# A fused transformer layer with test-time training: row loads per batch, epsilons on GpSimd, the last residual sum on VectorE, another list of steps

### Which function is being tuned?

```python
def _l2norm(t):
    return t / (jnp.linalg.norm(t, axis=-1, keepdims=True) + 1e-05)

def _newtonschulz5(G):                       # 64x64 matrices, 16 heads
    X = X / (jnp.sqrt(jnp.sum(X * X, axis=(1, 2), keepdims=True)) + 1e-07)
    for a, b, c in NS_COEFFS:                # five sets
        A = X @ X.transpose(0, 2, 1)
        B = b * A + c * (A @ A)
        X = a * X + B @ X
    return X

def step(carry, xi):                         # one chunk of 128 rows
    gate = silu(q @ W0^T); out = (gate * (q @ W2^T)) @ W1^T
    # gradients dw0, dw1, dw2 from k, v, the rates lr0..lr2; momentum M * mean(m)
    dw0 = _newtonschulz5(dw0); dw1 = _newtonschulz5(dw1); dw2 = _newtonschulz5(dw2)
    # W_i <- (W_i + dw_i) / (row norm + 1e-5) * (row norm of the initial W_i)

def attn(x):
    qkv = x @ Wqkv
    # test-time training on silu(qkv), with q and k through _l2norm, step over the chunks,
    # rms norm of out, gain o_norm_g, scale silu(x @ Ws + bs)
    # plus softmax attention of 2 heads of 128 over a window of 128, on qkv itself
    return (ttt_out + attn_out) @ Wo

def ffn(x):
    return gelu(x @ proj1.T + proj1_bias) @ proj2.T + proj2_bias

x = x + layernorm(attn(layernorm(x)))
x = x + layernorm(ffn(layernorm(x)))
```

### What does the change do?

- The rows of a chunk (x_in for the first norm, x1 for the residual sum) are loaded by four transfers of 128 KB, one per batch, in place of one of 512 KB. From the second on each waits on SyncE for the landing of the one before it, other than in rows_in of chunk 1, whose four are issued in a row.
- The additions of epsilon to the norms of q and k (nqe) and of the momentum (fro_e) move from VectorE to GpSimd, behind the power on that engine. In RM one VectorE instruction adds epsilon and multiplies by the reciprocal of the initial row norm, which a new step WR works out once; a reciprocal then gives the factor (three small instructions become two).
- The attention's row bias comes straight from the masked reduction, which now scales by -SCALE and takes the minimum; the small VectorE instruction that made it is gone.
- In the last chunk F2N subtracts the mean before it waits for rstd, and one VectorE instruction then multiplies by rstd and adds x1. GpSimd has no part in it there.
- VectorE sets `ones` first, ahead of its semaphore increments; its other constants become the step CO, and `half` and `neg_half` are set on GpSimd. TensorE runs 7 matmuls on `ones` in place of 8.
- ORDER is another list over the whole kernel. PLAN, the assignment of PSUM banks, is worked out from it.

```diff
 ORDER = steps("""
-    XT.0.0 LN1.0.0 LNX.0.0 LN1.0.1 LN1.0.2 QK.0.0 LN1.0.3 LNX.0.1 XT.0.1 SI.0.0 LNX.0.2 LNX.0.3 VV.0.0 QK.0.1 XT.0.2
-    VV.0.1 NQ.0.0 XT.0.3 SI.0.1 VV.0.2 NQ.0.1 QK.0.2 SI.0.2 QK.0.3 WI.0 NR.0.0 NR.0.1 TR.0.0 LN1.1 VV.0.3 NQ.0.2
-    SI.0.3 NQ.0.3 TR.0.1 LNX.1 NR.0.2 MS.0 NR.0.3 SM.0 TR.0.2 TR.0.3 WX.0.0 WX.0.1 WX.0.2 WN.0 XT.1 KL.0.0 KL.0.1
-    S.0.0 S.0.1 KL.0.2 TR.0.4 TR.0.5 TR.0.6 TR.0.7 KL.0.3 TR.0.8 TR.0.9 SP.0 FE.0.0 FW.0.0 FW.0.1 DH.0 FE.0.1 GB.0.0
-    GB.0.1 EL.0.0 EL.0.1 OE.0 ELB.0.0 PT.0.0 OUT.0.0 OUT.0.1 ELB.0.1 MU.0.0 MU.0.1 MU.0.2 EY.0 OY.0 MR.0.0 MR.0.1
-    QK.1.0 QK.1.1 QK.1.2 DW.0.0 DW.0.1 MR.0.2 VV.1.0 QK.1.3 SS.0.0 SS.0.1 PT.0.1 PV.0.0 S.0.2 S.0.3 CT.0.0 SS.0.2
-    SN.0.0 VV.1.1 VV.1.2 PT.0.2 PT.0.3 SI.1.0 SN.0.1 SN.0.2 PV.0.1 VV.1.3 TX.0.0.0 PV.0.2 PV.0.3 TX.0.0.1 TX.0.0.2
...
-    F1.3.5.0 NT.3.2 F1.3.6.0 NT.3.3 F1.3.7.0 F1.3.0.1 F1.3.1.1 F1.3.2.1 F1.3.3.1 F1.3.4.1 F2.3.0 F1.3.5.1 F1.3.6.1
-    F1.3.7.1 F2N.3.0 F2.3.1 F2.3.2 F2N.3.1 F2N.3.2 F2.3.3 F2N.3.3
+    EY.0 XT.0.0 CO.0 LN1.0.0 QK.0.0 LNX.0.0 LN1.0.1 LN1.0.2 LN1.0.3 XT.0.1 LNX.0.1 LNX.0.2 LNX.0.3 SI.0.0 VV.0.0
+    VV.0.1 NQ.0.0 XT.0.2 XT.0.3 QK.0.1 SI.0.1 WI.0 LN1.1 NQ.0.1 VV.0.2 QK.0.2 WX.0.0 VV.0.3 SI.0.2 LNX.1 MS.0 NR.0.0
+    NQ.0.2 QK.0.3 SI.0.3 SM.0 NQ.0.3 XT.1 SP.0 TR.0.0 TR.0.1 TR.0.2 TR.0.3 NR.0.1 NR.0.2 NR.0.3 KL.0.0 KL.0.1 WX.0.1
+    VV.1.0 WN.0 WX.0.2 VV.1.1 VV.1.2 VV.1.3 S.0.0 S.0.1 TR.0.4 TR.0.5 TR.0.6 TR.0.7 TR.0.8 TR.0.9 KL.0.2 FE.0.0 FW.0.0
+    FE.0.1 EL.0.0 EL.0.1 ELB.0.0 ELB.0.1 FW.0.1 DH.0 KL.0.3 GB.0.0 GB.0.1 QK.1.0 QK.1.1 OE.0 OUT.0.0 OUT.0.1 SI.1.0
+    SI.1.1 QK.1.2 SI.1.2 DW.0.0 DW.0.1 MU.0.0 MU.0.1 MU.0.2 MR.0.0 QK.1.3 MR.0.1 SS.0.0 MR.0.2 PT.0.0 PT.0.1 S.0.2
...
+    F1.3.6.0 NT.3.3 F1.3.7.0 F1.3.0.1 F2N.2.3 F1.3.1.1 F1.3.2.1 F1.3.3.1 F1.3.4.1 F1.3.5.1 F1.3.6.1 F1.3.7.1 F2.3.0
+    F2N.3.0 F2.3.1 F2.3.2 F2N.3.1 F2.3.3 F2N.3.2 F2N.3.3
 """)
...
             def rows_again(c):
-                sp.dma_start(x1[:, c % 2, :, :], rows(c)).then_inc(S["x_again"].sem, 16)
+                for b in range(BATCH):
+                    if b:
+                        sp.wait_ge(*S["x_again"](c, 16 * b))
+                    sp.dma_start(x1[:, c % 2, b, :], x[b, bass.ts(c, CHUNK), :]).then_inc(S["x_again"].sem, 16)
 
             def rows_in(c):
 
                 sp.wait_ge(*(S["xn"](c - 1, 1) if c > 1 else S["first_xn"](0, BATCH)))
-                sp.dma_start(x_in[:, :, :], rows(c)).then_inc(S["x_in"].sem, 16)
+                for b in range(BATCH):
+                    if b and c > 1:
+                        sp.wait_ge(*S["x_in"](c, 16 * b))
+                    sp.dma_start(x_in[:, b, :], x[b, bass.ts(c, CHUNK), :]).then_inc(S["x_in"].sem, 16)
...
             pe.wait_ge(warm, 1)
-            for n in range(8):
+            for n in range(7):
                 pe.matmul(BANK[7][:, (n % 4) * P:(n % 4 + 1) * P], ones[:, :], ones[:, :], start=True, stop=True)
...
         def _(dve):
+            dve.memset(ones[:, :], 1.0).then_inc(warm, 1)
             for name in RAISED_AHEAD["vector"]:
                 dve.sem_inc(S[name].sem)
...
+            def CO(c):
+
+                dve.memset(small_bias[:, 0:12], BASE_LR_INV)
+                dve.memset(ones_avg[:, :], 0.5 / CHUNK)
+                for r in range(2):
+                    for k in range(2):
+                        last = dve.memset(ones_blk[64 * r:64 * r + 64, 64 * k:64 * k + 64], float(r == k))
+                last.then_inc(prepared, 1)
...
             def NR(c, b):
-                dve.wait_ge(*S["nq"](c, b + 1))
                 n = 8 if learns(c) else NH
-                dve.tensor_scalar(nqe[:, b, 0:n], nq[:, b, 0:n], 1.0e-5, None, ALU.add).then_inc(S["nq_eps"].sem, 1)
                 dve.wait_ge(*S["nq_eps"](c, b + 1))
                 dve.reciprocal(rq[:, b, 0:n], nqe[:, b, 0:n]).then_inc(S["rq"].sem, 1)
...
                 for hd in range(NAH):
-                    last = dve.tensor_tensor_reduce(masked[:, b % 2, hd, seen(c):], window(ps, c, hd), mask_of(c), 1.0,
-                                                    -3.0e38, ALU.add, ALU.max, smax[:, b, hd:hd + 1])
+                    last = dve.tensor_tensor_reduce(masked[:, b % 2, hd, seen(c):], window(ps, c, hd), mask_of(c), -SCALE,
+                                                    3.0e38, ALU.add, ALU.min, nmax[:, b, hd:hd + 1])
                 last.then_inc(S["masked"].sem, 1)
-                dve.wait_ge(*S["masked"](c, b + 1))
-                dve.tensor_scalar(nmax[:, b, :], smax[:, b, :], -SCALE, None, ALU.mult).then_inc(S["neg_max"].sem, 1)
...
             def F2N(c, b):
+                if c == CHUNKS - 1:
+                    dve.wait_ge(*S["f2_mv"](c, b + 1))
+                    dve.tensor_scalar(f2_n[:, b, :], f2[:, b, :], mv4[:, b, 0:1], None, ALU.subtract).then_inc(S["f2_n"].sem, 1)
+                    wait_apart(dve, S["f2_n"](c, b + 1))
+                    dve.wait_ge(*S["f2_rstd"](c, b + 1))
+                    stt(outb[:, b, :], f2_n[:, b, :], rstd4[:, b:b + 1], x1[:, c % 2, b, :], ALU.mult, ALU.add).then_inc(S["outb"].sem, 1)
+                    return
...
-            dve.memset(ones[:, :], 1.0).then_inc(warm, 1)
-            dve.memset(neg_half[:, :], -0.5)
-            dve.memset(half[:, :], 0.5)
...
             def NQ(c, b):
                 pool.wait_ge(*S["ssq"](c, b + 1))
                 n = 8 if learns(c) else NH
                 tt(nq[:, b, 0:n], ssq[:, b, 0:n], half[:, 0:n], ALU.pow).then_inc(S["nq"].sem, 1)
+                pool.wait_ge(*S["nq"](c, b + 1))
+                pool.tensor_scalar(nqe[:, b, 0:n], nq[:, b, 0:n], 1.0e-5, None, ALU.add).then_inc(S["nq_eps"].sem, 1)
...
             def F2N(c, b):
+                if c == CHUNKS - 1:
+                    return
```

More of the change, by code:

```diff
@@ L112 @@
     xt_ps=15, XT=15, a_ps=15, A=15, b_ps=15, B=15, x_ps=15, X=12, U=3,
-    u_sq=3, u_ss=3, u_n=3, u_eps=3, u_r=3, u_f=3, W=3, w_ps=3, WT=3,
-    s_ps=4, masked=4, neg_max=4, prob=4, psum_r=4, pt_ps=4, pT=4, pv_ps=4, comb=4, ct_ps=4, cT=4,
+    u_sq=3, u_ss=3, u_n=3, u_eps=3, u_f=3, W=3, w_ps=3, WT=3,
+    s_ps=4, masked=4, prob=4, psum_r=4, pt_ps=4, pT=4, pv_ps=4, comb=4, ct_ps=4, cT=4,
     wo_ps=4, wo_st=4, wo_mv=4, wo_var=4, wo_rstd=4, wo_n=4, x1=4,
@@ L118 @@
     f2_ps=4, f2=4, f2_st=4, f2_mv=4, f2_var=4, f2_rstd=4, f2_n=4, outb=4,
-    w_sq=1, w_ss=1, w_norm=1,
-    x_in=16, x_again=16, stored=64,
+    w_sq=1, w_ss=1, w_norm=1, w_inv=1,
+    x_in=64, x_again=64, stored=64,
 )
@@ L142 @@
-    QK.1.0 QK.1.1 QK.1.2 DW.0.0 DW.0.1 MR.0.2 VV.1.0 QK.1.3 SS.0.0 SS.0.1 PT.0.1 PV.0.0 S.0.2 S.0.3 CT.0.0 SS.0.2
-    SN.0.0 VV.1.1 VV.1.2 PT.0.2 PT.0.3 SI.1.0 SN.0.1 SN.0.2 PV.0.1 VV.1.3 TX.0.0.0 PV.0.2 PV.0.3 TX.0.0.1 TX.0.0.2
-    MS.1 CT.0.1 NA.0.0.0 NA.0.0.1 NA.0.0.2 WO.0.0 WO.0.1 CT.0.2 SI.1.1 NB.0.0.0 NB.0.0.1 SI.1.2 NB.0.0.2 WON.0.0
-    WON.0.1 CT.0.3 SI.1.3 WO.0.2 NX.0.0.0 NX.0.0.1 WO.0.3 NX.0.0.2 SM.1 WON.0.2 WON.0.3 TX.0.1.0 TR.1.0 TX.0.1.1
-    TX.0.1.2 L2.0.0 L2.0.1 MM.1 NA.0.1.0 NA.0.1.1 NA.0.1.2 NB.0.1.0 NB.0.1.1 L2N.0.0 TR.1.1 TR.1.2 NB.0.1.2 TR.1.3
@@ L147 @@
[L147 to L181, removed]
@@ new lines @@
+    VV.1.0 WN.0 WX.0.2 VV.1.1 VV.1.2 VV.1.3 S.0.0 S.0.1 TR.0.4 TR.0.5 TR.0.6 TR.0.7 TR.0.8 TR.0.9 KL.0.2 FE.0.0 FW.0.0
+    FE.0.1 EL.0.0 EL.0.1 ELB.0.0 ELB.0.1 FW.0.1 DH.0 KL.0.3 GB.0.0 GB.0.1 QK.1.0 QK.1.1 OE.0 OUT.0.0 OUT.0.1 SI.1.0
+    SI.1.1 QK.1.2 SI.1.2 DW.0.0 DW.0.1 MU.0.0 MU.0.1 MU.0.2 MR.0.0 QK.1.3 MR.0.1 SS.0.0 MR.0.2 PT.0.0 PT.0.1 S.0.2
+    S.0.3 SS.0.1 OY.0 SS.0.2 PV.0.0 PV.0.1 PT.0.2 PT.0.3 CT.0.0 SN.0.0 SN.0.1 SN.0.2 PV.0.2 PV.0.3 CT.0.1 WO.0.0
+    TX.0.0.0 TX.0.0.1 TX.0.0.2 NA.0.0.0 NA.0.0.1 NA.0.0.2 WO.0.1 CT.0.2 SM.1 CT.0.3 WON.0.0 NB.0.0.0 NB.0.0.1 NB.0.0.2
@@ new lines @@
+    MS.1 NX.0.0.0 NX.0.0.1 WON.0.1 L2.0.0 L2.0.1 L2N.0.0 WO.0.2 WO.0.3 MM.1 WON.0.2 NX.0.0.2 WR.0 TX.0.1.0 TX.0.1.1
+    TX.0.1.2 TR.1.0 WON.0.3 NA.0.1.0 NA.0.1.1 L2N.0.1 NA.0.1.2 SI.1.3 NB.0.1.0 TR.1.1 TR.1.2 L2.0.2 L2.0.3 TR.1.3
+    NB.0.1.1 NB.0.1.2 NT.0.0 NT.0.1 NX.0.1.0 NX.0.1.1 NX.0.1.2 L2N.0.2 LN1.2 L2N.0.3 NQ.1.0 NT.0.2 TX.0.2.0 TX.0.2.1
+    TX.0.2.2 NT.0.3 S.1.0 NA.0.2.0 NA.0.2.1 NA.0.2.2 F1.0.0 F1.0.1 NB.0.2.0 NB.0.2.1 NB.0.2.2 F1.0.2 NQ.1.1 F1.0.3
+    NR.1.0 NX.0.2.0 NX.0.2.1 NX.0.2.2 TX.0.3.0 TX.0.3.1 NQ.1.2 NQ.1.3 F1.0.4 TX.0.3.2 F1.0.5 NR.1.1 NA.0.3.0 NA.0.3.1
@@ new lines @@
+    NA.0.3.2 MP.1 F1.0.6 NB.0.3.0 NB.0.3.1 NB.0.3.2 SP.1 NX.0.3.0 NX.0.3.1 NX.0.3.2 LNX.2 TX.0.4.0 TX.0.4.1 TX.0.4.2
+    NR.1.2 NR.1.3 F1.0.7 NA.0.4.0 NA.0.4.1 NA.0.4.2 TR.1.4 TR.1.5 F2.0.0 TR.1.6 NB.0.4.0 NB.0.4.1 NB.0.4.2 TR.1.7
+    KL.1.0 KL.1.1 XT.2 S.1.1 KL.1.2 NX.0.4.0 NX.0.4.1 RN.0.0 NX.0.4.2 RN.0.1 RN.0.2 TR.1.8 RM.0.0 RM.0.1 KL.1.3 RM.0.2
+    F2.0.1 F2.0.2 F2N.0.0 F2.0.3 WX.1.0 WX.1.1 WX.1.2 TR.1.9 QK.2.0 FE.1.0 FE.1.1 FW.1.0 FW.1.1 DH.1 GB.1.0 GB.1.1
+    OUT.1.0 EL.1.0 EL.1.1 ELB.1.0 ELB.1.1 OUT.1.1 OE.1 QK.2.1 QK.2.2 MU.1.0 QK.2.3 DW.1.0 DW.1.1 MU.1.1 MU.1.2 MR.1.0
@@ new lines @@
```

(46 more changed lines are left out.)

31 lines of the change are left out of this document (15 added, 16 removed).

### What does the profiler show before the change?

How to read it: one execution, slowest core, us unless ns; L and a number is a source line. 1 busy time by engine, 2 the same in 40 slices (tenths; PEclk the granted TensorE clock), 3 DMA queues, 4 the chain that set the end, 5 groups by cost and what they waited for, 6 DMA issues and landing times.

```text
span 386.7 us, 15982 instructions
## 1 busy us (share of the span) xinstructions
PE 369.2 (95%) x6758; PEld 294.9 (76%) x6758; DVE 271.5 (70%) x729; ACT 219.2 (57%) x436; POOL 191.7 (50%) x267
## 2 busy tenths in 40 slices
...
DMA packets 12342, 10.85 MB, mean 28 GB/s; under 512 B 4208, under 2 KB 11760, under 8 KB 12272
## 3 DMA queue, kind: packets, MB, share of 16 engines
...
## 4 chain that ended last, share of the span: by engine, by line
PE 83%; DVE 8%; issue 3%; POOL 3%; ACT 2%; POOLq 0%; DVEq 0%; ACTq 0%
PE pair L788 14%; PE pair L777 14%; PE pair L708 6%; PE pair L686 6%; PE pair L696 5%; PE pair L677 5%; PE pair L558 5%; PE pair L743 3%; PE pair L586 3%; PE pair L758 3%; PE pair L567 3%; PE pair L727 3%; PE pair L734 2%; PE pair L657 2%; PE pair L624 1%
## 5 line engine op out<-in xcount | busy, mean ns | idle before, releaser
L777 PE MATMUL pair<-xn2T,p1T 128*128 128x512 f32 (+1 forms) x160 | 59.2, 513 | 0.0
L788 PE MATMUL pair<-p2T,h 128*128 128x256 f32 x256 | 57.0, 379 | 0.0
L788 PEld LDWEIGHTS pair<-p2T,h 128*128 128x128 f32 x256 | 48.1, 190 | 6.3
L1411 POOL TENSOR_SCALAR var<-mv 128x1 f32<-128x1 f32 (+1 forms) x55 | 14.1, 256 | 67.4 <-DVE mv L1367 30.5
L1029 ACT ACTIVATE h<-pair,b 128x512 f32<-128x512 f32 (+1 forms) x40 | 24.1, 602 | 35.5 <-PE pair L777 35.5
L777 PEld LDWEIGHTS pair<-xn2T,p1T 128*128 128x128 f32 x160 | 28.8, 190 | 17.6 <-issue 15.5
L1406 POOL TENSOR_TENSOR nq<-ssq,half 128x8 f32<-128x8 f32 (+1 forms) x16 | 23.8, 1498 | 37.2 <-DVE ssq L1128 37.1
L1052 DVE SCALAR_TENSOR_TENSOR A<-pair,eye 128x512 f32<-128x512 f32 x45 | 28.5, 680 | 11.1 <-PE pair L686 11.1
L1406 POOL TENSOR_TENSOR rstd<-var,neg_half 128x1 f32<-128x1 f32 (+1 forms) x55 | 32.9, 598 | 4.6
L820 ACT ACT_TABLE_LOAD x26 | 33.4, 1283 | 2.1 <-PEq L1548 1.7
L1052 DVE SCALAR_TENSOR_TENSOR B<-pair,eye 128x512 f32<-128x512 f32 x45 | 28.4, 681 | 6.5 <-PE pair L696 6.3
...
## 6 DMA issues: line engine op xcount, KB each, us to landing
...
```

The source lines that it names most:

```text
L777: mm_ = pe.matmul(ps[:, at], p1T[:, k, n * P:(n + 1) * P], xn2T[:, k, at], start=(k == 0), stop=(k == KC - 1))
L788: mm_ = pe.matmul(ps[:, 0:DIM], h[:, n, b * P:(b + 1) * P], p2T[:, n, :], start=(n == 0), stop=(n == HC - 1))
```

### How fast was the old version?

| | |
|---|---|
| time, median of 3 executions (lowest to highest) | 387.1 us (386.88 to 387.57) |
| profiled execution: its time, its span | 388.49 us, 386.7 us |
| TensorE matmul (PE) busy | 369.2 us, 95% |
| VectorE (DVE) busy | 271.5 us, 70% |
| ScalarE (ACT) busy | 219.2 us, 57% |
| GpSimd (POOL) busy | 191.7 us, 50% |
| PE busy from 15 to 30 us of the span | 4.22 + 3.38 + 3.02 = 10.62 us of 15 |
| PE busy from 380 us to the end | 1.13 us |
| chain that ended last, by engine | PE 83%, DVE 8%, issue 3%, POOL 3%, ACT 2% |

### What happened to the run time?

About level: a run takes 0.46% less time than it did.

The changed kernel takes 386.69 us (median; 384.72 to 388.39), the kernel before 387.81 us beside it: a ratio of 0.9954, with an interval of 0.9934 to 0.9973, which is 0.46% or 1.8 us. The ratio is that of the means of 20 executions each (386.39 and 388.19 us); the two medians alone would give 0.9971. The profiled execution of the changed kernel took 387.44 us, its span is 385.3 us (before: 386.7). The executions of one kernel spread over 2 to 5 us, so a difference of 1 us between two traces is one draw, and only the ratios weigh whole kernels.

A forecast was written before the change was run, and what follows sets the result against it. TensorE was taken to bound nearly the whole kernel, busy 369.2 of 386.7 us. Savings of 0.9 us at the start, 1.4 in the first chunk and 0.5 at the end sum to 2.8 us, giving 384.4 us, range 382.2 to 386.8.

The forecast's parts named there:

- the start: Matmuls on ones, 3.06 to 6.81 us: ones set earlier and one matmul gone make the normalized rows the limit, 0.9 us saved.
- the first chunk: 15 to 30 us: earlier second-chunk norms, moved VV steps and epsilon off VectorE save 1.4 of 3.6 us TensorE idle time.
- the end: Last sum: one VectorE instruction, estimated at 0.45 us, replaces GpSimd's 0.72 us sum and ends some 0.5 us earlier.
- what lies between 35 and 380 us: Middle of the kernel: the change's effects on VectorE and GpSimd there are mostly hidden behind TensorE.
- The way to the other side: First chunk: four second-chunk row loads hold its norms by 3 to 5 us, unfilled, making 389 us; chance of slower 0.14.

### Why was the prediction right in direction, and which of its steps failed?

The prediction was 384.4 us, 2.8 us less than before: 0.9 us at the start, 1.4 us in the first chunk by the new list, 0.5 us at the end. The kernel came out at 386.69 against 387.81 us, a ratio of 0.9954 (0.9934 to 0.9973). That is inside the range of 382.2 to 386.8 us by 0.1 us, and partly by luck: every term came out smaller than expected, the start and the first chunk at less than half, and two waits of TensorE that no term had cancel in large part: a hole of 2.03 us behind two large row loads, which went, and 1.21 us for late rows, which came.

**The main cause of the measured gain, as far as the timed kernels settle it, is the changed instructions (all edits but the list and the row loads); the loads add nothing to it that shows, and the sign of the new list's share is open.** With the changed instructions alone the kernel took 388.06 us (0.9973, 0.9948 to 0.9998), about 1.0 us less, and its trace has 0.49 us of that at the start and 0.52 us at the end. With the changed instructions, the last chunk's rows loaded early and whole, and the old list throughout, the kernel took 385.77 us (0.9923, 0.9887 to 0.9960), no less a gain than that of the whole change. With the new list, the same early load and the old instructions it took 389.27 us (0.9998, 0.9972 to 1.0025). Three pairs of kernels differ mainly in the instructions: 0.9973 against 1 (alone), 0.9923 against 0.9968 (with the early load), 0.9931 against 0.9998 (with the new list), which is 0.27, 0.45 and 0.67%. Two differ mainly in the list: 0.9931 against 0.9973 with the changed instructions, 0.42% for it, and 0.9998 against 0.9968 with the old ones, 0.30% against it. Each single ratio is uncertain by 0.25 to 0.37%, and the difference of two by more. The parts also depend on each other: with the new list and the old instructions TensorE waits 1.54 us at 34.97 us for VectorE, whose epsilons and bias instructions stand ahead of its copies of the transposed q and k, and no kernel with the changed instructions has that wait. So some of the 0.67% is the list's need of these instructions, and the 0.30% says nothing against the list with them.

**The start, 0.9 us expected, was mis-sized.** The prediction held that `ones`, set earlier, lets TensorE begin earlier. `ones` was there at 0.99 instead of 2.93 us, and TensorE still began at 3.06 us, as in the kernel before: the idle time before that, which the profile had put down to `ones`, is now marked issue, so `ones` had not been what held it. What remains is the one matmul less (3.75 to 3.32 us); the first transposes came 0.43 us earlier and the first projection 0.35 us. GpSimd's new work there, the four instructions for `eye` (1.15 us), moved the first normalized rows from 5.35 to 5.46 us.

**The first chunk, 1.4 us expected from the new list, is the step that failed.** Half of its mechanism is in the trace. Of the two waits that were to shrink, 2.3 us for the second chunk's rows and 1.3 us for q and k, the first stayed as long and came earlier (2.50 us before 22.21 us, in the kernel before 2.25 us before 25.64 us). The second went, because the second chunk's projections (VV) were moved there, and TensorE's idle time from 15 to 35 us fell from 4.79 to 2.50 us. But the transposes of q and k began 1.77 us later (30.73 against 28.96 us), not because of the moved projections, but because q and k were ready later: VectorE, held by the second chunk's row loads, kept GpSimd idle for 3.23 us, to 19.39 us; from there GpSimd worked without a gap of over 0.1 us and gave the last normalized batch at 30.58 us, before at 28.82. The gradients came 1.27 us later (45.28 against 44.01 us), and the moved work was missing behind them: from 35 to 60 us the idle time rose from 0.54 to 2.72 us. From 8 to 80 us it fell from 6.05 to 5.39 us. The prediction had seen that part would be lost again and took 1.4 of 3.6 us; 0.66 us, less than half of the 1.4, was left in this trace, and the timed kernels show none of it for certain.

**The end, 0.5 us expected, came out at 0.37 us** (5.57 to 5.20 us from the last matmul to the end of the span). With the old list and the changed instructions it was 0.52 us (5.05 us). The new list puts the last instruction of the third batch (0.48 us at 381.63) beside GpSimd's rstd of the fourth, which then takes 0.77 instead of 0.57 us. The two engines meet elsewhere too: before, VectorE's epsilon took 1.00 us at 18.54 us, beside GpSimd's multiplication from 18.48 to 19.52 us, but 0.15 us at 17.88 us, beside GpSimd's power from 16.82 to 18.50 us. The Trainium skill, "SBUF — State Buffer", section "SBUF: two separate sides", says that the two engines share one pair of ports, which a GpSimd instruction, or a VectorE instruction of certain kinds, holds to its end. The 1.00 us agrees, as that epsilon ended 0.02 us after the multiplication; the 0.15 us shows that not every GpSimd instruction held VectorE up.

**What the prediction did not have at all is the hole.** It took what lies between 35 and 380 us for hidden. The trace of before had 2.03 us there, marked issue, behind two 512 KB loads issued 0.51 us apart. With one of the two loads of the kernel before issued early and nothing else changed, the hole is gone and the kernel took 387.27 us (0.9968, 0.9939 to 0.9996). The changed kernel's chained loads also remove it, but they take so long (issued from 171.49 to 188.05 us) that VectorE stands 2.76 us for the last chunk's rows and TensorE 1.21 us after it. With whole loads put back in the changed kernel this wait went and a hole of 0.99 us came; it took 386.27 us (0.9931, 0.9904 to 0.9957). The loads' own share of the whole change is therefore about nothing that the intervals can tell, on the good side or the bad.

How the loads make the hole is shown in part. In all five traces with both loads in flight TensorE goes on 2.1 to 2.9 us after a packet of the instruction queue, and the packet comes early enough when one load is away. Smaller holes, such as 0.57 us at 73.23 us in the kernel before, follow a packet in the same way with no load in flight, which speaks for the packet. That this packet holds TensorE's instructions is inferred: the trace doesn't name its receiver. The Trainium skill, "Advanced Engine Details and Errata", section "ISA Cache", gives cache lines of 16 KB, which hold 256 instructions. The profile of the kernel before has 54 such packets, 0.88 MB in all or 16.3 KB each, and TensorE's 2 x 6758 instructions (matmuls and weight loads) divided by 256 are 52.8, which agrees.

**The way to the other side that the prediction named, the norms of q and k held by the second chunk's row loads, did happen, but was paid for.** The norm of the second chunk's rows, ahead of the first chunk's, held VectorE 2.08 us for four row loads, and the transposes of q and k came 1.77 us later, not 3 to 5; the moved projections filled that time on TensorE.
